# The end of a fused expert, attention and expert kernel: a later turn, a reordered front, and the second four experts first

### What does this kernel compute?

```python
def ffn(x, gate_w, gate_b, expert_w, expert_b):       # x: 4, 1024, 128; eight experts
    gate = einsum('bsd,ed->bse', x, gate_w) + gate_b
    _, idx = top_k(gate, 2)
    counts = zeros(8).at[idx.reshape(-1)].add(1.0)
    expert_out = relu(einsum('bsd,ehd->bseh', x, expert_w) + expert_b)
    return einsum('bseh,e->bsh', expert_out, counts) / idx.size

x = x + 0.5 * ffn(layernorm(x), ...)
x = x + attention(layernorm(x), ...)                  # causal, 16 heads of width 8
x = x + 0.5 * ffn(layernorm(x), ...)
```

### What does the change do?

- The second turn of the last-but-one group, which serves the last group, is behind slot 30 instead of 28.
- GpSimd takes the power for the deviations of the third batch behind the last mask instead of ahead of it.
- The front of the third batch is behind the output products of the last batch, together with the last batch's front, on TensorE and ScalarE.
- The reciprocal of the last group is behind the normalizing of two batches instead of one; the normalized chunks get four buffers in turn instead of two, for which the loaded reciprocals move to other buffers.
- In the last expert layer each chunk's second four experts come first on TensorE and VectorE. The first chunk's second four (multiplied early by the unscaled weights, read out and scaled by ScalarE) are added in three operations ahead of its first four, instead of in four behind them.

```diff
+LAST_TURN_SLOTS = (11, 30)
+def turned_at(n, s):
+    slots = LAST_TURN_SLOTS if n + 2 == N_GROUP else TURN_SLOTS
+    return slots.index(s) if s in slots and n + 1 < N_GROUP else None
...
+        rec_t = [[ews_flat[:, p * CH:(p + 1) * CH] for p in range(2)],
+                 [xn[p][:].rearrange("p t c -> p (t c)") for p in range(2)],
+                 [xnt[p][:] for p in range(2)], [ews_flat[:, p * CH:(p + 1) * CH] for p in range(2)]]
+        xn_last = xn + [acc[p][:].rearrange("p (t c) -> p t c", c=C) for p in range(2)]
...
                     if last and b == MASKED[-2]:
-                        for it in range(B - 1):
+                        for it in range(B - 2):
                             inverse_deviations(2, it)
...
+            inverse_deviations(2, B - 2)
             for p in range(2):
...
-            front(2, 0, B - 1)
-            front(2, B - 1, B)
+            front(2, 0, B - 2)
+            front(2, B - 2, B)
...
-                reached(v, tp_ready[f][p], it)
+                if f == 0:
+                    reached(v, tp_ready[f][p], it)
+                elif it > 1:
+                    reached(v, tp_ready[f][p], it - 1)
+                dst = xn[p] if f == 0 else xn_last[(2 * it + p) % 4]
...
-                def expert(c, e):
+                def expert(c, i):
+                    e = i if f == 0 else (i + 4) % E
...
-                def early_expert(e):
-                    total = (x_sb[:, 0:TPC, :], acc[0][:].rearrange("p (t c) -> p t c", c=C))[e % 2]
-                    v.wait_ge(exp_used[2][1], e - 3)
-                    if e < 6:
-                        v.wait_ge(exp_used[2][0], e - 1)
-                    else:
-                        v.wait_ge(early_added, e - 5)
-                    nc.vector.tensor_tensor(total, total, early[e - 4], ALU.add).then_inc(early_added, 1)
+                def early_experts():
+                    tiles, second_sum = x_sb[:, 0:TPC, :], acc[0][:].rearrange("p (t c) -> p t c", c=C)
+                    v.wait_ge(exp_used[2][1], 1)
+                    nc.vector.tensor_tensor(tiles, tiles, early[0], ALU.add).then_inc(early_added, 1)
+                    v.wait_ge(exp_used[2][1], 4)
+                    nc.vector.tensor_tensor(second_sum, early[1], early[3], ALU.add).then_inc(early_added, 1)
+                    v.wait_ge(early_added, 1)
+                    nc.vector.tensor_tensor(tiles, tiles, early[2], ALU.add).then_inc(early_added, 1)
...
-                if it == 0:
+                if it == B - 3:
                     invert(N_GROUP - 1)
...
-                    for s in range(2):
+                    for s in (0, 1) if f == 0 else (1, 0):
                         if f == 2 and c == 0 and s == 1:
                             continue
...
-            ffn_front(2, 0, B - 1)
+            ffn_front(2, 0, B - 2)
             for p in range(2):
                 output_products(B - 1, p, out_ps)
-            ffn_front(2, B - 1, B)
+            ffn_front(2, B - 2, B)
             experts(2)
```

More of the change, by code:

```diff
@@ L156 @@
         S_RING.append(("slot", _n, _s))
-        if _s in TURN_SLOTS and _n + 1 < N_GROUP:
-            S_RING.append(("turn", _n + 1, TURN_SLOTS.index(_s)))
+        if turned_at(_n, _s) is not None:
+            S_RING.append(("turn", _n + 1, turned_at(_n, _s)))
 S_INDEX = {entry: index for index, entry in enumerate(S_RING)}
@@ L280, in build @@
         ews_flat = ews[:].rearrange("p e c -> p (e c)")
-        rec_t = [[acc[p][:] for p in range(2)], [ews_flat[:, p * CH:(p + 1) * CH] for p in range(2)],
-                 [xnt[p][:] for p in range(2)], [acc[p][:] for p in range(2)]]
+        rec_t = [[ews_flat[:, p * CH:(p + 1) * CH] for p in range(2)],
+                 [xn[p][:].rearrange("p t c -> p (t c)") for p in range(2)],
+                 [xnt[p][:] for p in range(2)], [ews_flat[:, p * CH:(p + 1) * CH] for p in range(2)]]
+        xn_last = xn + [acc[p][:].rearrange("p (t c) -> p t c", c=C) for p in range(2)]
         parts_dram = nc.dram_tensor("parts_dram", [B, 2, 3, 2, L, T], BF16, kind="Internal").ap()
@@ L569, in add_second_sums @@
             def add_second_sums(f, c):
-                pool.wait_ge(exp_used[f][0], 4 * (c + 1))
+                if f == 0 or c < 2 * PAIRS - 1:
+                    pool.wait_ge(exp_used[f][0], 4 * (c + 1))
                 if f == 2 and c == 0:
-                    pool.wait_ge(early_added, 4)
-                elif f == 0 or c < 2 * PAIRS - 1:
+                    pool.wait_ge(early_added, 3)
+                else:
                     pool.wait_ge(exp_used[f][1], 4 * (c + 1))
@@ L794, in group @@
                                          scale=SCALE).then_inc(exp_done, 1)
-                    if s in TURN_SLOTS and n + 1 < N_GROUP:
-                        copy_maxima(n + 1, TURN_SLOTS.index(s))
+                    if turned_at(n, s) is not None:
+                        copy_maxima(n + 1, turned_at(n, s))
                     if s == Y_COPY_SLOT and not first:
@@ L817, in _ @@
                 act.wait_ge(late_ready, t + 1)
-                nc.scalar.activation(late[t], bank[4 + t][:], ACT.Relu).then_inc(late_relu, 1)
+                nc.scalar.activation(late[t], bank[t][:], ACT.Relu).then_inc(late_relu, 1)
         @block.vector
@@ L853, in normalize @@
                     v.wait_ge(rstd_ready[f], it + 1)
-                reached(v, tp_ready[f][p], it)
+                if f == 0:
[3 more added lines that the diff above has]
+                dst = xn[p] if f == 0 else xn_last[(2 * it + p) % 4]
                 for t in range(TPC):
-                    ins = nc.vector.tensor_scalar(xn[p][:, t, :], x_sb[:, ds(tile + t, 1), :].rearrange("p a c -> p (a c)"),
+                    ins = nc.vector.tensor_scalar(dst[:, t, :], x_sb[:, ds(tile + t, 1), :].rearrange("p a c -> p (a c)"),
                                                   means[:, ds(tile + t, 1)], rstd[:, ds(tile + t, 1)],
@@ L964, in expert @@
                         v.wait_ge(exp_ready[f][s], c + 1)
-                    if e > 1:
-                        v.wait_ge(exp_used[f][(e - 2) // 4], 4 * c + (e - 2) % 4 + 1)
-                    if e == 1:
+                    if f == 2 and c == 0 and 4 <= i <= 5:
+                        v.wait_ge(early_added, 3)
+                    elif i > 1:
+                        before = (e - 2) % E
+                        v.wait_ge(exp_used[f][before // 4], 4 * c + before % 4 + 1)
+                    if i == 1:
                         atleast(v, x_done[f], c - 1)
@@ L999, in experts @@
                 for c in range(2 * PAIRS):
[L1000 to L1006, removed]
+                    for i in range(E):
+                        if f == 2 and c == 0 and i < 4:
+                            if i == 0:
+                                early_experts()
+                        elif f == 0 or c < 2 * PAIRS - 1 or i < 4:
+                            expert(c, i)
+                        if f == 0 and c > 0 and i in (3, 5, 7):
+                            chunk_statistics(c - 1, (i - 3) // 2)
                 if f == 0:
@@ L1166, in transpose_chunk @@
                     reached(pe, xnt_saved[f][p], it)
-                src, dst = (xn_second[2 * it + p], xnt_ps[p]) if f == 1 else (xn[p], work[p])
+                src = (xn[p], xn_second[2 * it + p], xn_last[(2 * it + p) % 4])[f]
+                dst = (xnt_ps if f == 1 else work)[p]
                 for t in range(TPC):
@@ L1245, in experts @@
                             ins = expert_product(c, s, t, ews)
-                            if f == 2 and c == 2 * PAIRS - 1 and s == 1:
+                            if f == 2 and c == 2 * PAIRS - 1 and s == 0:
                                 ins.then_inc(late_ready, 1)
-                        if f == 0 or c < 2 * PAIRS - 1 or s == 0:
+                        if f == 0 or c < 2 * PAIRS - 1 or s == 1:
                             ins.then_inc(exp_ready[f][s], 1)
@@ L1386, in group @@
                         maxima_unit(of, i)
-                    if s in TURN_SLOTS and n + 1 < N_GROUP:
-                        turn_maxima(n + 1, TURN_SLOTS.index(s))
+                    if turned_at(n, s) is not None:
+                        turn_maxima(n + 1, turned_at(n, s))
                     for d, b, i in values_at(s):
```

### Where does the old version spend its time?

The page is one execution under the profiler, slowest core; times in us unless marked ns, Lnnn a source line. Parts: engine busy times, 40 slices in busy tenths (PEclk is TensorE's granted clock), DMA queues, the critical chain, the costliest instruction groups (busy, mean ns, idle before and its releaser), DMA issues.

```text
span 640.4 us, 14012 instructions
## 1 busy us (share of the span) xinstructions
PE 594.4 (93%) x5322; PEld 272.2 (43%) x5322; DVE 544.5 (85%) x1157; ACT 394.7 (62%) x775; POOL 190.6 (30%) x309
## 2 busy tenths in 40 slices
PE   1989998989999999999999999999999898967995
PEld 0355444643444444444444444444444343423442
DVE  6667998799899999999999999999999935485777
ACT  1700235840588888888888888888888875621001
POOL 4202765980122223123222222222312414010121
PEclk9979999985599999999999999999999999978999
DMA  9200000438301201211211211112142000200111
GB/s 278 63 1 0 2 1 0 123 114 224 85 10 61 69 24 52 68 31 42 70 39 35 69 46 31 66 66 85 59 135 69 21 20 2 85 0 17 34 33 49
DMA packets 29171, 36.48 MB, mean 57 GB/s; under 512 B 8880, under 2 KB 18864, under 8 KB 29104
## 3 DMA queue, kind: packets, MB, share of 16 engines
q1 hardware_dynamic: 29104, 35.59, 18.5%
HBM read 22.11 MB, written 12.85 MB: 55 GB/s over the span
## 4 chain that ended last, share of the span: by engine, by line
PE 80%; DVE 12%; ACT 3%; issue 3%; POOL 2%; DMA 1%; POOLq 0%; SPq 0%; DVEq 0%; ACTq 0%
PE banks L1358 25%; PE banks L1340 19%; PE banks L1209 16%; PE banks L1326 10%; DVE pmax L1061 3%; PE banks L1176 3%; PE banks L1322 3%; PE banks L1169 1%; PE banks L1370 1%; DVE prob L1048 1%; PE banks L1309 1%; PE banks L1183 1%; DVE prob L1046 1%; DMA x_sb<-x 1%; POOL rstd L533 1%
## 5 line engine op out<-in xcount | busy, mean ns | idle before, releaser
L1061 DVE TENSOR_REDUCE pmax<-banks 128x1 f32<-128x512 f32 (+2 forms) x576 | 351.3, 682 | 12.2 <-PE banks L1326 11.2
L793 ACT ACTIVATE prob<-banks 128x512 f32<-128x512 f32 x576 | 312.6, 599 | 58.8 <-PE banks L1340 50.1
L1326 PE MATMUL banks<-stack_k,stack_q 48*128 48x128 bf16 (+2 forms) x1280 | 195.8, 272 | 1.7 <-DVE pmax L1061 1.6
L1358 PE MATMUL banks<-prob,v_st 128*32 128x256 f32 (+2 forms) x2304 | 185.6, 394 | 4.6 <-POOL prob L653 2.9
L1340 PE MATMUL banks<-stack_q,stack_k 50*128 50x512 bf16 (+3 forms) x768 | 188.1, 332 | 0.0
L653 POOL TENSOR_SCALAR_AFFINE_SELECT prob<-prob 128x512 f32<-128x512 f32 x128 | 79.8, 641 | 206.8 <-ACT prob L793 206.8
L1209 PE MATMUL banks<-ews,xnt_all 128*128 128x512 f32 x248 | 111.1, 610 | 5.2 <-DVE acc L972 2.6
L1340 PEld LDWEIGHTS banks<-stack_q,stack_k 50*128 50x128 bf16 x768 | 54.5, 95 | 126.5 <-ACT prob L793 103.5
L1326 PEld LDWEIGHTS banks<-stack_k,stack_q 48*128 48x128 bf16 x1280 | 87.4, 96 | 24.3 <-DVE pmax L1061 14.2
L1209 PEld LDWEIGHTS banks<-ews,xnt_all 128*128 128x128 f32 x248 | 48.2, 196 | 65.8 <-issue 58.2
L1358 PEld LDWEIGHTS banks<-prob,v_st 128*32 128x32 f32 x2304 | 46.3, 108 | 58.4 <-issue 42.2
(11 more groups left out here) (120 smaller groups left out, 412.5 us busy)
## 6 DMA issues: line engine op xcount, KB each, us to landing
y_dram<-y_sb SPq DMA_DIRECT2D x16, 256.0 KB, 3.3
stack_q<-parts_dram SPq DMA_DIRECT2D x32, 96.0 KB
stack_k<-parts_dram SPq DMA_DIRECT2D x32, 96.0 KB
parts_dram<-parts SPq DMA_DIRECT2D x3, 768.0 KB, 5.9
parts_dram<-parts SPq DMA_DIRECT2D x9, 256.0 KB, 6.2
x_sb<-x SPq DMA_DIRECT2D x4, 512.0 KB, 6.2
stack_q<-parts_dram SPq DMA_DIRECT2D x32, 64.0 KB
stack_k<-parts_dram SPq DMA_DIRECT2D x32, 64.0 KB
```

Source lines behind the costliest of these rows:

```text
L793: nc.scalar.activation(prob[:, s % N_PBUF, :], st_ps[index % N_ST][:], ACT.Exp, scale=SCALE).then_inc(exp_done, 1)
L1061: ins = nc.vector.tensor_reduce(pmax[:, j, qt:pieces[-1][0] + 1:step, c:c + 1], work[w][:].rearrange("p (a t) -> p a t", t=tiles * P), AX. ...
L1326: ins = nc.tensor.matmul(work[w][:, col:col + tiles * P], stack_q[r][rows, j // 2, qt * P:(qt + 1) * P], stack_k[r][rows, j // 2, k0 * P:( ...
L1358: ins = nc.tensor.matmul(y_ps[j * HROW:(j + 1) * HROW, q % CH:q % CH + w], v_st[n % 2][:, kt, j, place:place + HROW], prob[:, (HG * b + j) ...
```

### What were the times without the change?

| what | before |
|---|---|
| median of 3 runs | 644.9 us (643.84 to 648.3) |
| the profiled execution's own time | 642.08 us |
| its span | 640.4 us |
| PE, DVE, ACT, POOL busy | 93%, 85%, 62%, 30% of the span |
| 536 to 545 us (last values) | PE busy 6.15 of 9.00 us, granted clock 0.91 |
| 545 to 560 us (front of three batches, last output products) | PE busy 13.60 of 15.00 us |
| 560 to 567 us (norm of the last batch) | PE busy 2.12 of 7.00 us, granted clock 0.78 |
| 567 to 577 us (last gates, top two, counts) | PE busy 9.01, DVE busy 8.14 of 10.00 us, granted clock 0.81 |
| 577.42 to 581.12 us (the products of chunk 0 with the first four experts) | PE busy 3.70 us, x8 |
| 582 to 600 us (experts) | PE busy 16.30 of 18.00 us, x34, granted clock 0.91 |
| 600 to 627 us (experts) | PE busy 27.00 of 27.00 us, x64, granted clock 1.00 |

### What did the forecast say?

Waits in the last 130 us were taken to set the end, with TensorE bounding the expert stage. Gains of 0.5 + 1.4 + 3.3 = 5.2 us off 644.9 us gave 639.8 us, range 636.5 to 643.0 us.

### Faster or slower?

Run time went down by 1.1%.

| | before | changed |
|---|---|---|
| median | 646.5 us (642.26 to 649.04, 8 runs) | 638.73 us (637.84 to 641.06, 8 runs) |
| ratio | | 0.9892, 95% interval 0.9866 to 0.9919 |
| the profiled execution's own time, its span | 642.08 us, 640.4 us | 637.84 us, 636.1 us |
| granted clock over the profiled execution | 0.956 | 0.954 |

The kernel is 1.1% faster. The ratio times 646.5 us is 7.0 us, with 5.2 to 8.7 us for the interval. The profiled execution of before was among the shortest of its kernel, so the two spans differ by only 4.3 us. The PE counts in the lines (x8, x120) are matmul instructions, and where the text counts products of the experts by eight or 120 it means these; the product of one token tile with four experts is two of them.

A forecast was written before the change was run, and what follows sets the result against it.

The forecast's parts named there:

- The experts' term: Last expert layer: second four experts first removes TensorE's 2.58 us wait, plus half of 1.4 us on slower matmuls; 3.3 us.
- The front's term: Third batch's power and front moved later: residual add 4.5 us earlier, gating over 24 tiles starting near 564.8 us; 1.4 us gained.
- The turn's term: Second turn for the last group, two slots later: covers TensorE's 1.81 us wait, bounded by landing of turned maxima; 0.5 us.
- The way to the other side: Last group opens late, gating over 24 tiles starts after 569 us, clock also falls in the experts; gives 646 us.

### Why was the prediction right, and where it missed?

The prediction was 639.8 us from 644.9 us, a gain of 5.2 us (the subtraction gives 639.7); measured were 638.73 us against 646.5 us, a gain of 7.0 us with an interval of 5.2 to 8.7 us. The direction was right and the gain was taken too small, at the lower end of the interval. That the time itself was hit to 1.1 us is partly luck: the eight runs gave the kernel before 1.6 us more than the three runs that the prediction started from. The sum of the terms, too, comes near the 5.6 us of the profiles because its errors cancel: 0.5, 1.4 and 3.3 us were forecast, and nothing, 1.0 and 4.54 us came. The prediction gave 0.72 to a change within 1%, and the measured one is 1.1%, which the 95% interval (0.8% to 1.3%) does not separate from 1%.

**The main cause is the order of the experts.** With the second four experts of each chunk first, TensorE goes from the first chunk straight to the second, into four banks that ScalarE had read by 579.48 us, 1.7 us before they were needed, and no longer stands 2.58 us for VectorE. The stage's 120 matmul instructions took 56.31 us and now take 51.77 us, 4.54 us less. With this order alone the kernel took 640.88 us against 645.3 us (ratio 0.9936, 0.9911 to 0.996), and these instructions took the same 51.77 us. With all else but this order it took 642.98 us (ratio 0.9983, 0.9961 to 1.0005), with the 56.31 us of before.

**The experts' term was mis-sized: 3.3 us forecast, 4.54 us measured.** The mechanism was as said, the wait of 2.58 us going away. The prediction priced the slower products behind the wait at 1.4 us, which is what the first four of them lost, and counted half of it without a reason. The traces show 1.96 us beside the wait (4.54 less 2.58). With six unused matmul instructions put in the wait of the kernel before, so that TensorE was busy but got its bank no sooner, the stage took 54.61 us: 1.70 us came back through the clock alone. The last 0.26 us lies in the eight products ahead of the wait, which took 3.70 us where eight of the unbroken 120 take 3.45 us; why was not tested. The granted clock in the four us behind the wait (583.70 to 587.70 us) was 0.59 before, and from 582 to 590 us it was 1.00 with the extra instructions and in the changed kernel. The two levels behind these means are 1.2 and 2.4 GHz. The Trainium skill, page "TensorE: Matmul & The Clock Gate", section "What's actually happening", says that "the default state is throttled, and activity releases the throttle"; the traces agree, with 0.59 behind the idle stretch and 1.00 where TensorE had gone on.

**The front's term was 1.4 us, and 1.0 us arrived, but not by the steps that were named.** The term is for the third batch's power behind the last mask and its layer norm and gates behind the last output products. The prediction let the gating over 24 tiles start 1.4 us earlier (its own rows, 566.32 less 564.8, give 1.5) and let that reach the end. Counted from the first output product of the last group, the mask moved up by the 1.6 us forecast, and the value products behind it took 1.07 us instead of 1.71 us (granted clock from 542 to 546 us 1.00, against 0.68), so that the last sums were copied 2.2 us earlier. The residual add came 5.1 us earlier (4.5 forecast). As forecast, most of that was lost at once, because the gating over 24 tiles has to wait for the third batch's front: it started 2.3 us earlier (1.5 forecast), and the last counts came 2.7 us earlier. What the prediction missed is the step behind. The first chunk's eight early products, made with the unscaled weights of the second four experts, wait for the count of the 24 tiles. They started at 571.05 us after 3.79 us of idle TensorE, ran at a granted clock of 0.64 (570 to 574 us) and took 5.37 us instead of 3.67. The product of the counts, which gives the experts' weights, stands behind them on TensorE, so the last counts, ready at 574.42 us, were taken up at 576.25 us and the weights were only 1.0 us earlier. With everything but the new order of the experts the same 5.37 us were there, and the first scaled product came 1.2 us earlier than before (59.44 us behind the first output product, against 60.63). With the early products of the changed kernel released as soon as the gates of the 24 tiles had been read, the first scaled product came 1.15 us earlier, and then the experts' products took 53.79 us instead of 51.77 behind another idle stretch of 3.61 us; that kernel took 638.72 us, against 638.73 us for the changed one.

**The turn's term was 0.5 us and brought nothing.** The second turn of the maxima for the last group stands two slots later on TensorE. The prediction looked for a bound in the landing of the turned maxima. The bound was GpSimd. In both kernels it splits the maxima and then masks, and the value products need the masks: TensorE's wait of 1.81 us at the turn became 0.93 us there plus 1.01 us at the values. These lines of the kernel before show that the mask's end (510.16 plus 2.12 us) already set those products:

```profile
510.16 2.12 POOL L653 TENSOR_SCALAR_AFFINE_SELECT prob<-prob 128x512 f32<-128x512 f32 x2
...
512.33 0.42 PE L1358 MATMUL banks<-prob,v_st 128*32 128x128 f32 x8
```

No kernel with the turn alone was run; this is read from the two traces, which agree at 8.28 us from the last maxima to the first output product.

**The way to the other side did not occur.** The prediction named one way to 646 us, a last group that opens late. It needed the gating over 24 tiles after 569 us and a lower clock in the experts; the gating began at 565.33 us and the clock was 1.00 from 578 to 627 us.

**What stays open.** From the first output product of the last group to the end the profiles show 123.61 us before and 117.98 us after, a gain of 5.6 us. The timing says 7.0 us, and 5.6 lies inside its interval. The two parts of the change, run alone against the 645.3 us of 23 further runs of the kernel before, gained 4.1 and 1.1 us, together 5.2 us. Part of the 7.0 us may therefore be the spread of the kernel before, whose eight runs had their median 1.2 us above the 23. Single executions of it differ by up to 6.8 us. The mean granted clock was 0.943 to 0.956 in executions of the kernel before and 0.950 to 0.954 in those of the changed kernel. Losses of clock that come in some executions and not in others were seen in two places: 1.2 to 1.5 us from 511 to 516 us in three of six profiles, and 1.6 us on the early products (5.27 us against 3.67) in one of the kernel before with the extra instructions, ahead of these. Whether the change also makes such losses rarer was not settled.

### What carries over to other kernels?

A wait of TensorE can cost more than its length: price the products behind it at the lower clock too, here 1.7 us beside a wait of 2.58 us. Starting work sooner can open a new gap elsewhere, and the gap then charges its own clock, as the released early products did: look at what TensorE does between the early work and the next thing that it has to wait for. When two banks of work alternate, begin with the one that another engine frees first. And before a wait is covered with other work, look at the next thing that the same late engine has to deliver, here GpSimd's masks behind the split maxima.

### What did the runs show of the hardware?

Idle stretches of 2.6 to 3.8 us of TensorE were followed by a lower granted clock in three places: 1.7 us more on the eight early products behind 3.79 us, 2.0 us more on the experts behind 3.61 us, and 1.7 us behind the 2.58 us wait of the kernel before. A fourth place was run-dependent: around the wait of 0.9 to 1.8 us near 510 us the clock stayed at 1.00 in three profiles and fell to 0.63 to 0.70 from 512 to 516 us in the other three, which cost 1.2 to 1.5 us. The length of the idle time alone does not decide it: with the extra products in the kernel before, the early products took 5.27 us behind only 1.13 us of idle time.

GpSimd's small operations were slower while VectorE multiplied two SBUF operands: in the changed kernel the cast of the maxima took 0.79 us at 510.13 us against a median of 0.20 us over 32, the subtraction 0.54 us against 0.22 us, and two masks 2.12 us against 1.22 us at 537.78 us. Together that was about 1.8 us around the moved turn, and the kernel before shows the same three durations. The Trainium skill, page "SBUF — State Buffer", section "Who interferes with whom", gives VectorE and GpSimd a shared port pair with "an exclusive lock"; the trace agrees in direction, and no run here took VectorE's products away to prove it.
